# Preparing the edge lists inside the first table block of a graph transformer kernel, and three smaller moves

## The diff under test

The separate preparation block goes. Its steps become methods of a class `Prepare` that the first `tables` block calls between its own steps: x in parts of 8 tiles, the transposes of x one group of four ahead of each second block, the edge lists transposed in blocks 10 to 22, one step of VectorE's work at the end of each block from block 4. The first and last node of each tile go to DRAM as transposed rows. x is scaled in both layers by VectorE, from the masked copies that it makes anyway, in place of GpSimd. In `edges`, ScalarE copies the indices, two chunks ahead. The last quarter of the last chunk, all padding, isn't gathered.

```diff
-        prepare(nc, sb, sem, banks, x, src, dst, etype, ntype, x_t, ntype_b, edge_ix, windows, ident,
-                ramp, tile_sel, head_sel, head_rep, head_exp, head_sum, lane, dst_pad, places, edge_masks,
-                tile_masks)
...
+def turn_plan():
+    plan = {b: [] for b in range(-1, NBLK)}
+    plan[-1] = [("x", 0), ("x", 1)]
+    for g in range(2, NT_GROUPS):
+        plan[2 * (g - 2)].append(("x", g))
+    plan[9].append(("ends", 0))
+    for g in range(NG):
+        plan[10 + g].append(("edges", g))
+    return plan
...
             @block.sync
             def _(sp):
+                if prep:
+                    prep.load_x(sp, 0)
+                    prep.load_ntype(sp, 0)
                 for w, a in ((wk, Wk), (wv, Wv), (wq, Wq)):
...
+                if prep:
+                    prep.load_x(sp, 1)
+                    prep.load_ntype(sp, 1)
+                    for b in range(NBLK):
+                        prep.sp_block(sp, b)
+                        store(b)
+                    sp.wait_ge(prep.masks_out, 80)
+                    sp.wait_ge(prep.windows_in, 16)
+                else:
+                    with sp.Fori(0, NBLK) as b:
+                        store(b)
...
-                    typed_rest(0, 0)
-                    typed_rest(1, 1)
...
-                    pool.tensor_tensor(x_t[:, n0:n1], x_t[:, n0:n1], part[0][:, :], ALU.mult).then_inc(s["factor"], 1)
...
+                def scale(b):
+                    x_b = x_t[:, b * NB:(b + 1) * NB]
+                    dve.wait_ge(s["masked"], (blocks(b) + 1) * NT)
+                    if b == 0:
+                        dve.wait_ge(s["gates"], 3 * (l + 1))
+                    v.tensor_scalar(x_b, masked[b % 2][:, 0, :], rest[:, 0:1], None, ALU.mult).then_inc(s["x_scaled"], 1)
+                    for t in range(1, NT):
+                        dve.wait_ge(s["x_scaled"], blocks(b) * NT + t)
+                        v.scalar_tensor_tensor(x_b, masked[b % 2][:, t, :], rest[:, t:t + 1], x_b, ALU.mult, ALU.add).then_inc(s["x_scaled"], 1)
...
                 for b in range(NBLK):
                     evac(b, 0)
                     evac(b, 1)
+                    if prep and b in CASTS:
+                        prep.cast(dve, CASTS[b])
+                    scale(b)
                     if b + 2 < NBLK:
                         mask(b + 2)
+                    if b >= 4:
+                        next(more, None)
...
                 for b in range(NBLK):
                     project(b)
+                    if prep:
+                        prep.turn(pe, b)
                     query(b, 0)
...
-                        if nxt and q == 1:
-                            index(nxt)
...
+                        if isinstance(ch.turn, int) and ch.c == NCH - 1 and q == NQ - 1:
+                            continue
...
+                def index(ch):
+                    was = ch.before(3)
+                    if was:
+                        act.wait_ge(s["keys_t"], was.quarters(NQ - 1))
+                    a.activation(ix[ch.tri][:, :], edge_ix[:, bass.ds(ch.c, 1), 0:CT].rearrange("p a k -> p (a k)"), ACT.Copy).then_inc(s["indexed"], 1)
...
+                    if nxt and not (isinstance(nxt.turn, int) and nxt.c == NCH - 1):
+                        index(Chunk(l, nxt.turn, nxt.k + 1))
```

More of the change, by code:

```diff
@@ L131, in hgt_kernel @@
     queries = nc.dram_tensor("queries", [NPAD, D], F32).ap()
-    dst_pad = nc.dram_tensor("dst_pad", [TILES, TE], I32).ap()
+    tile_ends = nc.dram_tensor("tile_ends", [2, NG * P], I32).ap()
     places = nc.dram_tensor("places", [TILES, TE], BF16).ap()
@@ L173, in hgt_kernel @@
         for l in range(L):
-            tables(nc, l, node_sems, banks, x_t, acc, ntype_b, Wk, Wq, Wv, pri, Watt, Wmsg, Wa, skip, w_h, table, queries)
+            with ExitStack() as first:
+                prep = None
+                if l == 0:
+                    prep = Prepare(nc, lambda n, shape, dt: sb(n, shape, dt, first), sem, banks, x, src, dst, etype, ntype, x_t, acc,
+                                   ntype_b, edge_ix, windows, ident, ramp, tile_sel, head_sel, head_rep, head_exp, head_sum, lane,
+                                   tile_ends, places, edge_masks, tile_masks)
+                tables(nc, l, node_sems, banks, x_t, acc, ntype_b, Wk, Wq, Wv, pri, Watt, Wmsg, Wa, skip, w_h, table, queries, prep)
             edges(nc, l, edge_sems, banks, acc, edge_ix, windows, ident, ramp, tile_sel, head_sel,
@@ L180, in hgt_kernel @@
                 node_rows(nc, out_sems, banks, x_t, acc, ntype_b, ident, w_h, x, out)
[L183 to L277, removed]
-                pool.affine_select(out=mid, in_=mid, compare_op=ALU.is_ge, fill=0.0, base=0,
-                                   pattern=[[-HD, H]], channel_multiplier=1).then_inc(ident_step, 1)
-                pool.wait_ge(ident_step, 6)
-                pool.affine_select(out=mid, in_=mid, compare_op=ALU.is_ge, fill=0.0, base=HD - 1,
-                                   pattern=[[HD, H]], channel_multiplier=-1).then_inc(ident_step, 1)
-                pool.iota(lane[:, :], [[0, 1]], base=0, channel_multiplier=-1,
-                          allow_small_or_imprecise_dtypes=True).then_inc(ident_step, 1)
-                pool.iota(ramp[:, :], [[1, TE]], base=0, channel_multiplier=0,
[L286 to L292, removed]
-                dve.wait_ge(consts, 1)
-                v.tensor_reduce(tile_sel[:, :], ident[:, :].rearrange("p (t h) -> p t h", h=H), X_AXIS, ALU.add).then_inc(sels, 1)
-                v.tensor_reduce(head_sel[:, :], ident[:, :].rearrange("p (t h) -> p h t", h=H), X_AXIS, ALU.add).then_inc(sels, 1)
-                dve.wait_ge(edges_in, 16 * 9)
-                v.tensor_copy(dst_f[:, :, :], dst_i[:, :, :]).then_inc(prep, 1)
-                v.scalar_tensor_tensor(row_f[:, :, :], src_i[:, :, :], float(ET), et_i[:, :, :], ALU.mult, ALU.add).then_inc(prep, 1)
-                dve.wait_ge(prep, 1)
-                first = dst_f[:, :, 0:1].to_broadcast([P, NG, TE])
-                last = dst_f[:, :, TE - 1:TE].to_broadcast([P, NG, TE])
-                d = dst_f[:, :, :]
-                v.tensor_tensor(rel_f[:, :, :], d, first, ALU.subtract).then_inc(prep, 1)
-                dve.wait_ge(prep, 3)
-                v.tensor_copy(rel_h[:, :, :], rel_f[:, :, :]).then_inc(places_made, 1)
-                v.memset(masks[:, :, M_A:M_A + TE + 1], -BIG).then_inc(prep, 1)
-                v.memset(masks[:, :, M_AM:M_AM + 1], 0.0).then_inc(prep, 1)
-                v.memset(masks[:, :, M_DM + TE:M_W], 0.0).then_inc(prep, 1)
-                v.tensor_tensor(masks[:, :, M_AM + 1:M_AM + TE], dst_f[:, :, 1:TE], dst_f[:, :, 0:TE - 1], ALU.is_equal).then_inc(prep, 1)
-                v.tensor_tensor(masks[:, :, M_CM:M_CM + TE], d, first, ALU.is_equal).then_inc(prep, 1)
-                v.tensor_tensor(masks[:, :, M_DM:M_DM + TE], d, last, ALU.is_equal).then_inc(prep, 1)
-                dve.wait_ge(prep, 9)
-                for k, (to, of, n) in enumerate(((M_A + 1, M_AM + 1, TE - 1), (M_C, M_CM, TE), (M_D, M_DM, TE))):
-                    v.tensor_scalar(masks[:, :, to:to + n], masks[:, :, of:of + n], 1.0, BIG, ALU.subtract, ALU.mult).then_inc(prep, 2)
-                dve.wait_ge(ntype_in, 16)
-                v.tensor_copy(ntype_b[:, 0:N], ntype_i[:, :]).then_inc(places_made, 1)
-                dve.wait_ge(ends_in, 48)
-                v.memset(rowm[:, :], 0.0).then_inc(rows_made, 1)
-                v.tensor_tensor(goes_on[:, :], first_i[:, :], last_i[:, 0:CT], ALU.is_equal).then_inc(rows_made, 1)
-                v.tensor_tensor(whole[:, :], first_i[:, :], last_i[:, 1:CT + 1], ALU.is_equal).then_inc(rows_made, 1)
-                dve.wait_ge(rows_made, 3)
-                f = R_W // 2
-                v.tensor_tensor(rowm[:, f + R_A:f + R_A + CT], goes_on[:, :], whole[:, :], ALU.mult).then_inc(rows_made, 1)
-                v.tensor_copy(rowm[:, f + R_C:f + R_C + CT], goes_on[:, :]).then_inc(rows_made, 1)
-                v.tensor_copy(rowm[:, f + R_CR:f + R_CR + CT - 1], goes_on[:, 1:CT]).then_inc(rows_made, 1)
-                v.tensor_tensor(rowm[:, f + R_AR:f + R_AR + CT - 1], goes_on[:, 1:CT], whole[:, 1:CT], ALU.mult).then_inc(rows_made, 1)
-                dve.wait_ge(rows_made, 7)
-                v.tensor_scalar(rowm[:, 0:f], rowm[:, f:2 * f], 1.0, BIG, ALU.subtract, ALU.mult).then_inc(rows_made, 2)
-            @block.tensor
-            def _(pe):
-                pe.wait_ge(consts, 1)
-                pe.wait_ge(x_loaded, 32)
-                for g in range(NT_GROUPS):
-                    if g >= 2:
-                        pe.wait_ge(put, g - 1)
-                    for k, b in enumerate(range(g * 4, min(g * 4 + 4, XT))):
-                        n = P if b < XT - 1 else XR
-                        last = nc.tensor.transpose(banks[g % 2][:, k * P:k * P + n], x_in[0:n, b, :], ident[0:n, 0:n])
-                    last.then_inc(turned, 1)
-                pe.wait_ge(prep, 3)
```

(97 more changed lines are left out.)

224 lines of the change are left out of this document (added).

## What the kernel has to compute

```python
def hgt_layer(x, ntype, src, dst, etype, Wk, Wq, Wv, Wa, pri, Watt, Wmsg, skip):
    k = typed_linear(x, ntype, Wk).reshape(n, H, HD)      # H = 8 heads, HD = 16
    q = typed_linear(x, ntype, Wq).reshape(n, H, HD)
    v = typed_linear(x, ntype, Wv).reshape(n, H, HD)
    k_e, q_e, v_e = (k[src], q[dst], v[src])
    for t in range(ET):                                   # by type of edge
        m = (etype == t)[:, None, None]
        kw = kw + jnp.where(m, jnp.einsum('ehd,hdo->eho', k_e, Watt[:, t]), 0.0)
        mv = mv + jnp.where(m, jnp.einsum('ehd,hdo->eho', v_e, Wmsg[:, t]), 0.0)
    a = jnp.sum(kw * q_e, axis=-1) * pri.T[etype] / SQRT_D
    attn = softmax of a over the edges of one dst
    h = jax.ops.segment_sum((mv * attn[:, :, None]).reshape(-1, H * HD), dst, num_segments=n)
    h = typed_linear(h, ntype, Wa)
    alpha = jax.nn.sigmoid(skip)[ntype][:, None]
    return h * alpha + x * (1.0 - alpha)
# x = layernorm(x + layer_1(layer_0(x)))
```

## Where the time went without the edit

| what | value |
| --- | --- |
| time, median of 3 (lowest to highest) | 4691.02 us (4690.84 to 4695.14) |
| profiled execution, and its span | 4688.69 us, 4686.9 us |
| busy share PE, DVE, ACT, POOL | 80%, 74%, 67%, 73% |
| preparation, to the start of the first table block | 0 to 73.0 us |
| TensorE's first and last table matmuls, layer 0 | 81.7 to 245.7 us |
| edge phase of layer 0, first gather to end of last gather | 252.3 to 2289.7 us |
| 160 to 200 us (table block): PE, DVE, ACT, POOL busy, of 40 us | 39.88, 21.93, 17.37, 24.38 us |
| the same stretch: DMA share, GB/s | 0.66, 257 |
| 0 to 20 us: DMA share, GB/s | 0.94, 246 |
| 1000 to 2000 us (edges): PE, DVE, ACT, POOL busy | 800.51, 777.28, 731.85, 765.46 us |

### Its profile

One profiled execution on the slowest core, in us unless ns is written; L12 is line 12 of the kernel. 1 busy time (PEld: TensorE's weight loads), 2 busy tenths in 40 slices (PEclk: granted clock), 3 DMA queues, 4 the chain that ended last, 5 costly groups with the idle time before them and its releaser, 6 DMA issues. The chain is left out here.

```text
span 4686.9 us, 126508 instructions
## 1 busy us (share of the span) xinstructions
PE 3766.9 (80%) x28361; PEld 3408.0 (73%) x28361; DVE 3471.1 (74%) x12158; ACT 3153.4 (67%) x7273; POOL 3401.6 (73%) x3546
## 2 busy tenths in 40 slices
PE   4968878887877888778798887888887878788887
PEld 3867777777777777777676777777777777777777
DVE  3547777787777777777864777777777777777787
ACT  2456777777777777777533777777777777777774
POOL 3667777777777777777466777777777777777773
PEclk7989999999999999999898998999999999989988
DMA  6666666666666666666357666666666666666662
GB/s 178 264 208 190 198 197 196 194 191 195 196 194 190 194 196 198 197 193 191 103 191 255 182 196 194 194 190 194 197 194 193 190 193 195 193 188 195 196 196 68
DMA packets 743822, 897.53 MB, mean 191 GB/s; under 512 B 125226, under 2 KB 597918, under 8 KB 742814
## 3 DMA queue, kind: packets, MB, share of 16 engines
q1 hardware_dynamic: 586014, 464.57, 32.2%
q0 software_dynamic: 155136, 423.83, 31.9%
q10 hardware_dynamic: 1792, 0.10, 0.0%
HBM read 795.86 MB, written 92.18 MB: 189 GB/s over the span
## 5 line engine op out<-in xcount | busy, mean ns | idle before, releaser
L690 POOL DMA_INDIRECT edge_kv<-kv_table,edge_ix x3232 | 3074.5, 951 | 958.4 <-issue 886.9
L810 PE MATMUL bank<-edge_onehot,edge_msg 128*128 128x128 f32 x6464 | 956.7, 302 | 191.5 <-DVE edge_msg L885 190.7
L894 DVE TENSOR_TENSOR acc<-acc,bank 128x128 f32 x3232 | 919.1, 284 | 202.8 <-PE bank L815 61.4
L710 ACT ACTIVATE edge_dist<-ramp,edge_ix 128x128 bf16<-128x128 f32 x3232 | 1020.8, 388 | 0.0
L810 PEld LDWEIGHTS bank<-edge_onehot,edge_msg 128*128 128x128 f32 x6464 | 858.3, 211 | 220.5 <-issue 112.2
L781 PE MATMUL bank<-edge_spread,edge_qw 128*128 128x128 f32 x6464 | 922.0, 288 | 24.1 <-DMA edge_qw<-queries 22.7
L730 ACT ACTIVATE edge_qe<-bank 128x512 f32<-128x512 f32 x808 | 476.1, 589 | 663.0 <-PE bank L781 643.3
L797 PE MATMUL bank<-edge_prod,head_sum 128*128 128x128 f32 x6464 | 912.6, 292 | 0.3
L781 PEld LDWEIGHTS bank<-edge_spread,edge_qw 128*128 128x128 f32 x6464 | 834.0, 202 | 42.8 <-ACT edge_spread L724 23.6
L797 PEld LDWEIGHTS bank<-edge_prod,head_sum 128*128 128x128 f32 x6464 | 817.3, 202 | 18.1 <-DVE edge_prod L878 0.7
L789 PE MATMUL bank<-ident,edge_kv 128*128 128x128 f32 x3232 | 527.7, 288 | 269.0 <-DMA edge_kv<-kv_table,edge_ix 267.0
(11 more groups left out here) (141 smaller groups left out, 3647.7 us busy)
## 6 DMA issues: line engine op xcount, KB each, us to landing
edge_qw<-queries SPq DMA_DIRECT2D x3232, 64.0 KB
edge_pl<-places SPq DMA_DIRECT2D x202, 512.0 KB
kv_table<-tab_rows SPq DMA_DIRECT2D x100, 768.0 KB, 3.5
edge_kv<-kv_table,edge_ix POOLq DMA_INDIRECT x3232
edge_em<-edge_masks SPq DMA_DIRECT2D x202, 192.5 KB
queries<-tab_q_rows SPq DMA_DIRECT2D x50, 128.0 KB, 3.2
edge_tm<-tile_masks SPq DMA_DIRECT2D x202, 4.0 KB
ntype_i<-in_node_type SPq DMA_DIRECT2D x1, 3125.0 KB, 11.5
```

The lines of the kernel that those rows point to most:

```text
L690: pool.indirect_dma_start(kv[ch.tri][:, j, :], None, table[:, :], bass.IndirectOffsetOnAxis(ap=ix[ch.tri][:, j:j + 1], axis=0)).then_inc(s ...
L710: last = a.activation(dist[q % 2][:, k, :], ramp[:, :], ACT.Abs, bias=rel[:, j:j + 1], scale=-1.0)
L810: last = t_.matmul(ag_ps[q % 2][:, k * TE:(k + 1) * TE], msg[:, q * QT + k, :], onehot[ch.par][:, q * QT + k, :], start=True, stop=True)
L894: v.tensor_tensor(acc[:, bass.ds(at[j], TE)], acc[:, bass.ds(at[j], TE)], ag_ps[q % 2][:, k * TE:(k + 1) * TE], ALU.add).then_inc(s["added ...
```

## Measured

New time over old: 0.986, so faster.

The changed kernel takes 4624.69 us (median of 4, 4622.32 to 4629.99) beside 4690.93 us (median of 4) for the kernel before: ratio 0.986, 95% interval 0.9846 to 0.9874, 66 us less. The profiled execution has a span of 4620.6 us, 66.3 us under that of before.

The account below looks back on a forecast made before the run. The prediction took TensorE to bound the table blocks and GpSimd's gathers the edge phase. 65 us sooner less 32 us given back leaves 33 us; with 20 us and 7 us that sums to 60 us, so 4631 us, range 4603 to 4656 us.

Parts of the forecast that it names:

- The earlier start: Start of the kernel, up to the first table matmul: expected at about 17 us, 65 us sooner.
- The block gives 32 us back: First table block: transposes, late evacuations and crowded stores take back 32 us of the 65 us, leaving 33 us.
- Half of the 32 us: First table block: transposes of x and the edge lists join TensorE's full queue, some 16 us.
- The other 16 us: First table block: VectorE's late evacuations stall TensorE and loads crowd the first blocks' table stores, 16 us for both.
- VectorE's part: First table block: VectorE busy some 6.2 of 6.4 us a block, its late evacuations stalling TensorE; within the shared 16 us.
- The transfers' part: First blocks of the first table block: loads crowd the table's stores; within the 16 us shared with VectorE's late evacuations.
- The index copy is worth 20 us: Edge phase: taking the copy off GpSimd saves near 0.10 us in each of 202 chunks, 20 us.
- The padding is worth 7 us: End of each layer's edge phase: four gathers fewer end it up to 5 us sooner, counted as 7 us for both.
- The second table block stays as it was: Second table block: stays bound by TensorE, with about nothing won or lost.

## Afterwards

### Why the prediction held as a whole, and where its terms were off

The main cause of the 66 us is that the preparation no longer runs ahead of the first table block but inside it. The first table matmul starts at 14.3 us instead of 81.7 us, and the block then gives 21.3 us back, which leaves 46.1 us. With the old preparation kept separate and all the other moves made, the kernel took 4673.87 us, 0.9958 of the kernel before; the whole change is 0.986 of it. The difference is the same 46 us, within some 9 us. The old preparation also spent 19.7 us of its queue on two loads of last nodes that take 3.6 us in their new form; no run had the new form in a separate block, so what part of the 46 us that alone would give, up to 17 us by an estimate from the trace, is open.

**The earlier start** (forecast: first matmul at 17 us, 65 us sooner) was right, at 14.3 us and 67.4 us sooner.

**The block gives 32 us back** was the term furthest off; it is 21.3 us. Half of the 32 us, 16 us, was for the transposes on a full TensorE, and this half was mis-sized. Blocks with one transpose group of the edge lists take 6.59 us and those with a group of x besides 7.02 us, against 6.45 us without any: 0.14 us and 0.43 us a group, so 13 and 11 groups cost about 6.5 us. The forecast had its price from the old preparation, where the 49 transposes of x took 9.1 us. There the first 17 started mostly 0.21 us apart and the later ones of a group 0.11 us apart, as they do inside the table block (four in 0.43 us), and between groups TensorE also waited for its bank to be emptied.

The other 16 us were for late evacuations by a full VectorE and for transfers that crowd the table's stores in the first blocks. What these cost is about 15 us, but not for the reasons given, so that this half came out is in part luck. VectorE's part was mis-sized: with the scaling of layer 0 left out altogether, only 2.9 us went from the block. It was sized from masks of 0.56 us of busy time each, and those were long only because GpSimd scaled x beside them in the kernel before. With the scaling moved to VectorE and the old preparation kept, the same 75 masks take 27.4 us in place of 42.0 us, 0.42 us for each from start to end. VectorE is busy 126.5 of 184.8 us in the block, 5.1 us a block, not nearly all of it. The transfers' part was real: about 5 us in blocks 2 to 4, where the edge lists and x are loaded beside the table's first stores, as forecast, and 7 us in blocks 19 and 20, behind the 2.4 MB store of masks, which the forecast didn't have. With that store in seven pieces block 19 fell from 11.41 to 6.59 us, but blocks 20 and 21 rose to 9.44 and 8.27 us, where a small VectorE operation was held by GpSimd's memset of acc; with the memset in pieces too the late stall was gone and the block 7.8 us shorter than in the changed kernel.

**The index copy is worth 20 us** had the right mechanism: GpSimd paces the edge phase, and what delays a gather delays the end. The size was right or a little high. With the copies back on GpSimd the kernel took 4646.94 us, 17 us over the changed kernel by the ratios, and the gather stretches of the two layers were 9.6 and 6.4 us longer. One copy costs 0.08 us by the stretches and 0.10 us by the starts of the gathers around it, though it runs for 0.21 us, since most of it falls in the gap between two gathers.

**The padding is worth 7 us** was off. GpSimd has four gathers, 5.0 us, less to issue in each layer, but the last chunk's chain of sums and statistics on TensorE and VectorE takes over: the stretch from the last gather to the next stage grows from 39.5 to 43.1 us in layer 0 and from 107.5 to 110.6 us in layer 1. What is left is 1.4 and 1.9 us. With the padding gathered again the first stretch was 39.3 us, as before; the kernel took 4623.78 us, no difference that the runs can tell.

**The second table block stays as it was** held, 170.5 and 170.1 us, though VectorE does the scaling in it. The wait for the scaled transform was moved behind the first projections, which the forecast left out: TensorE's idle time ahead of that block falls from 9.64 to 8.12 us. The stage ahead of the block was 1.5 us shorter, but that isn't shown to come of it: with the same move and the old preparation kept, the idle time was 8.22 us and the stage 43.3 us, beside 43.1 us before.

By the stages of the two traces, the gains that were missed (13 us at the start, 1.9 us around the second table block) outweigh those that were too high (5 us of the copy, 3.7 us of the padding). So the sum, 60 us, came out near the 66 us of the medians because errors of both signs partly cancelled, not because each of its terms was good.

### What to carry to other kernels

Work that only later stages need can move into a stage that one engine bounds, if it is cut into steps smaller than the slack of a block; much of what it gives back comes from the steps that aren't: here 7 us behind one store of 2.4 MB, and once that was cut, 4 us behind one memset of 5.43 us. Before a saving at the end of a loop is counted, look at which chain ends there once the pacing engine is done. When a stage is moved, look also at what it spent its own time on: two loads that held a queue 19.7 us were made 16 us shorter by the way they were written. And the duration of an operation taken from a stretch with GpSimd at work is not its duration without it.

### What the runs showed of the hardware that wasn't expected

With the mask store in seven pieces, one 0.20 us operation of VectorE on 101x64 float32 took 5.22 us and ended 0.05 us after a GpSimd memset of 5.43 us. With the memset in pieces of about 0.32 us it took 0.46 us. In the kernel before the same shows less plainly: scaling three 128x128 weights took 4.95 us beside GpSimd's work, 0.67 us without, and three masks took up to 3.42 us in place of 1.09 us, in these rows of VectorE's timeline of the kernel before:

```profile
83.07 4.95 DVE L489 TENSOR_SCALAR w_h<-w_h,tab_gate 128x128 f32<-128x128 f32 x3
...
97.42 3.42 DVE L466 SCALAR_TENSOR_TENSOR tab_masked<-ntype_b,x_t 128x256 f32<-128x256 bf16 x3
```

The masks read two tensors from SBUF beside GpSimd operations that read it as well. The Trainium skill, page "SBUF — State Buffer", section "Who interferes with whom", says that a VectorE instruction with two SBUF inputs contends with a GpSimd instruction that reads SBUF; the 3.42 us agree, and so do the 1.09 us once GpSimd is idle. But not every mask was held: of the 48 of layer 0 that ran beside a GpSimd instruction, 11 took 0.75 to 2.74 us, all beside its comparisons with the node types (`tab_part`), and 37 took the usual 0.42 us.

A stop of TensorE costs more than its length: in the changed kernel, where TensorE stood still for 3.82 us up to 161.52 us, the granted clock was 0.66 over 160 to 170 us, and two sets of projections behind the stop took 2.93 and 2.48 us in place of 1.56 and 1.46 us.
